# Score products of an attention and feed-forward kernel: two tiles in every even slot instead of one in every slot

**Profiler page.** One profiled execution on the slowest core, in us unless ns is written; L12 is line 12 of the kernel. 1 busy time (PEld: TensorE's weight loads), 2 busy tenths in 40 slices (PEclk: granted clock), 3 DMA queues, 4 the chain that ended last, 5 costly groups with the idle time before them and its releaser, 6 DMA issues.

```text
span 2942.0 us, 53754 instructions; the slowest of 8 cores (2928.2 to 2942.0 us)
## 1 busy us (share of the span) xinstructions
PE 2813.3 (96%) x18247; PEld 1323.8 (45%) x18434; DVE 2370.1 (81%) x4028; ACT 1676.0 (57%) x1966; POOL 413.8 (14%) x1096
## 2 busy tenths in 40 slices
PE   4899999999978999999999999999999999999997
PEld 1444444444433444444444444444444444444443
DVE  2588888888747888888889888888888888888884
ACT  2788889989965455554554544444444444444442
POOL 3111111111001111111111111111111111111110
PEclk9999999999988999999999999999999999999998
DMA  8998867777746333333333332332332332332322
GB/s 157 199 242 229 233 167 211 201 188 206 190 136 167 73 82 72 87 82 76 83 85 74 80 80 71 76 80 72 75 81 72 76 80 71 76 80 71 76 69 58
DMA packets 547871, 337.07 MB, mean 115 GB/s; under 512 B 476560, under 2 KB 490896, under 8 KB 544656
## 3 DMA queue, kind: packets, MB, share of 16 engines
q1 hardware_dynamic: 496352, 217.69, 30.9%
q10 hardware_dynamic: 31744, 75.51, 8.9%
q0 software_dynamic: 19504, 40.42, 6.3%
HBM read 198.25 MB, written 76.55 MB: 93 GB/s over the span
## 4 chain that ended last, share of the span: by engine, by line
PE 87%; ACT 5%; DMA 3%; issue 3%; DVE 1%; ACTq 0%; POOL 0%; SPq 0%; DVEq 0%; POOLq 0%
PE pH L581 30%; PE pF L655 30%; PE pj L470 11%; PE pY L636 7%; PE pj L481 6%; DMA xs<-x 1%; PE pS L497 1%; PE pO L509 1%; PE pG L565 1%; DMA wst<-w1T 1%; PE pX L449 1%; ACT kT L683 1%; ACT kT L682 1%; ACT qT L683 1%; ACT qT L682 1%
## 5 line engine op out<-in xcount | busy, mean ns | idle before, releaser
L581 PE MATMUL pH<-w,uT 128*128 128x512 fp8e4 x4096 | 969.6, 380 | 4.7 <-DVE hb L1052 3.2
L655 PE MATMUL pF<-w,gT 128*128 128x512 fp8e4 x4096 | 968.6, 380 | 4.3 <-DMA gT<-gq 2.3
L781 ACT ACTIVATE hb<-hb 128x512 f32<-128x512 f32 x512 | 320.6, 626 | 981.0 <-DVE hb L1052 980.2
L655 PEld LDWEIGHTS pF<-w,gT 128*128 128x128 bf16 x4096 | 401.5, 98 | 490.5 <-issue 9.7
L581 PEld LDWEIGHTS pH<-w,uT 128*128 128x128 bf16 x4096 | 401.1, 98 | 490.5 <-issue 11.5
L470 PE MATMUL pj<-tT,wq 128*128 128x512 bf16 x1928 | 466.9, 384 | 26.3 <-issue 14.1
L1052 DVE SCALAR_TENSOR_TENSOR hb<-pH,two,b1b 128x512 f32<-128x512 f32 x512 | 380.8, 744 | 116.1 <-PE pH L581 109.0
L1057 DVE TENSOR_REDUCE gm<-hb 128x1 f32<-128x512 f32 x512 | 346.9, 678 | 17.8 <-ACT hb L781 16.8
L829 ACT ACTIVATE gq<-gq,mmag 128x1024 bf16<-128x1024 f16 x256 | 289.7, 1133 | 4.9 <-DVE gq L1073 4.9
L470 PEld LDWEIGHTS pj<-tT,wq 128*128 128x128 bf16 x2048 | 188.9, 99 | 229.7 <-issue 31.2
L481 PE MATMUL pj<-wq,tT 128*128 128x512 bf16 x1021 | 235.7, 381 | 11.3 <-ACT qT L683 7.4
(11 more groups left out here) (120 smaller groups left out, 2899.4 us busy)
## 6 DMA issues: line engine op xcount, KB each, us to landing
wst<-w1T ACTq DMA_DIRECT2D x64, 512.0 KB, 6.9
wst<-w2T ACTq DMA_DIRECT2D x64, 512.0 KB, 6.4
xs<-x POOLq DMA_DIRECT2D x120, 256.0 KB, 7.0
xb<-x SPq DMA_DIRECT2D x60, 512.0 KB
out<-fb SPq DMA_DIRECT2D x60, 512.0 KB
vscr<-vn SPq DMA_DIRECT2D x128, 128.0 KB, 6.5
vh<-vscr SPq DMA_DIRECT2D x120, 128.0 KB, 7.2
oscr<-oT SPq DMA_DIRECT2D x15, 1024.0 KB, 9.1
```

The lines of the kernel that those rows point to most:

```text
L581: ins = t.matmul(pH[:, n % 3, :], uT[b % 2][:, et, :], w1[:, ch, et, :], start=(et == 0), stop=(et == 7))
L655: ins = t.matmul(pF[:, 512 * half:512 * half + 512], gT[c % 2][:, kt, :], w2[:, kt, 512 * half:512 * half + 512], start=(kt == 0), stop=(k ...
L781: s.activation(hb[:, 512 * c:512 * c + 512], hb[:, 512 * c:512 * c + 512], ACT.Gelu).then_inc(SM["gE"], 1)
```

**Old kernel.**

| | before |
|---|---|
| time, median of 3 (lowest, highest) | 3100.25 us (2945.04, 3288.82) |
| profiled execution: its time | 2943.57 us |
| profiled execution: span of its slowest core | 2942.0 us |
| TensorE matmul busy | 2813.3 us (96%) |
| VectorE busy | 2370.1 us (81%) |
| ScalarE busy | 1676.0 us (57%) |
| from 660 to 760 us: TensorE, VectorE, ScalarE busy | 97.01, 84.40, 91.36 us of 100 |
| L497, the score products (TensorE matmul) | 3840, median 184 ns each, from 101.9 to 851.2 us |

**Reference program.**

```python
x = x + _layernorm(attn(_layernorm(x)))     # 16 heads of 64, softmax over heads
x = x + _layernorm(ffn(_layernorm(x)))      # 1024 -> 4096 -> 1024, quantized

# attn
qkv = x @ Wqkv.T + bqkv                     # q, k, v: (n, h, l, d)
energy = einsum('nqhd,nkhd->nhqk', q, k)
attention = softmax(energy / sqrt(e), axis=-1)
out = einsum('nhql,nlhd->nqhd', attention, v) @ Wo.T + bo

# ffn: bitlinear twice, with gelu between
xq = act_quant(rmsnorm(x)); wq = weight_quant(w)   # wq is -1, 0 or 1 times a scale
h = einsum('bsd,fd->bsf', xq, wq) + b
```

**Change tried.** The body of `scores` is left as it is. It is called for two tiles in each even slot and for none in an odd one: in slot s for the tiles s - 4 and s - 3. LAG_S is 4, nt is 64.

```diff
             for s in range(nt):
-                if s >= LAG_S:
+                if s >= LAG_S and s % 2 == 0:
                     scores(s - LAG_S)
+                    scores(s - LAG_S + 1)
                 if s == nt - 2:
                     y_half(0, 0)
                 proj_qk(s, 0)
```

**After the run.** The edit cost 0.57% of the run time.

The changed kernel is slower, by a little and beyond doubt: its time is 1.0057 times that of the kernel before, 95% interval 1.0042 to 1.0073, which is about 17 us of 2945 (0.0057 x 2945 = 16.8). The prediction had 2942 us. The chip has a second, slower state that falls on some executions of either kernel; the ratio leaves these out, while the plain medians (3005.4 us against 2945.62 us, 8 runs each) don't. The profiled execution took 2958.68 us, and the one of before 2943.57 us.

What follows compares the result with a forecast made beforehand. With TensorE almost always at work in the attention stage, 30 gaps of 0.25 us gave 7.5 us at most, of which 12 pairs kept 3 us: from 2945 to 2942 us, 8 times in 10 between 2930 and 2960 us.

Steps and rivals of the forecast that it cites:

- wherever they stand: Attention stage, TensorE: the 64 small score products of one tile take 0.66 us in any position; none is added or removed.
- The expected gain: TensorE's 0.25 us standstill between score products and projection goes 30 times: 7.5 us at most, 3 us kept by 12 pairs.
- The waits on ScalarE: Later attention slots: an odd slot coming 0.9 us early waits about 0.77 us for ScalarE's eviction; about 18 pairs keep nothing.
- 0.13 us of room: Later slots: ScalarE's eviction of the first projection ends at 711.73 us, the fourth projection, taking that bank, starts about 711.86 us.
- one of 18: Later stretch of the attention stage: about 18 pairs each have an odd slot waiting about 0.77 us on ScalarE.
- The strongest way to the slow side: Attention slots: even slots don't get back the 0.77 us odd ones wait; 18 times, 14 us longer, 2959 us.

**Why the prediction was wrong.**

**The small loss came from late code, which the sum had no term for.** The prediction put the products at 0.66 us a tile "wherever they stand". That step failed. Two tiles back to back are 256 instructions of TensorE in 1.27 us, as many as one packet of its code holds (151 packets for 38,659 records), and where a block of code ended inside such a pair, the next often wasn't there yet: TensorE stood still for 14 to 19 us a core inside the score products, where the kernel before had no stop at all; elsewhere in its slots that one had two to four stops on each of the six cores with complete records, of up to 2.5 us. In the changed kernel all 50 stops inside the products on these six cores begin where a block of 256 ends, and end 1.1 to 1.6 us after the next packet landed. With the second tile's products moved behind the third projection of the same slot and nothing else changed, these stops were gone, and the kernel took 0.9996 times the time of before, against 1.0057 for the change. With half as many score instructions (32 products of 64 columns a tile in place of 64 of 32) the pairs cost nothing to be seen (0.9966 with pairs and with one tile a slot). This is the main cause of the measured 17 us, with the clock that fell in its train. What stays open is why the packets came so late. The pair alone doesn't explain it: the blocks whose end brought a stop had lasted 1.3 to 9.4 us, and on one core the longest stop, 3.9 us, came behind a block of 7.0 us whose follower began to move 1.8 us after its end. Load on the DMA engines is a part: in one run without most of the weight loads the stops came to 6 to 13 us a core, on each less than the least of any core with them.

The Trainium skill, "Runtime: NRT & Kernel Launch", section "Instruction fetch mechanics", says that the sequencers fetch their code themselves in blocks of 16 KiB, 256 instructions, and that crossing into a new block is mostly hidden. The trace agrees with the size (16.4 KB, 256 records) and, as long as a block lasts 9 us or more as in the slots of the kernel before, nearly with the second as well, with two to four stops on a core; where blocks end inside a burst of 256 instructions in 1.27 us it isn't hidden, and stops of up to 4.7 us show.

**The expected gain wasn't there.** The prediction counted 0.25 us between the scores and the next projection, 30 times, 7.5 us at most and 3 us kept. That gap was an artefact of the record. It was read from a core of which 18,247 of 18,434 matmuls are in the trace; the row behind the gap has x7 where eight matmuls are issued, so a missing record looked like idle time. Core 1 of the same execution, whose record is complete, has no gap (timeline of the kernel before, TensorE, from 308 us):

```profile
308.14 0.66 PE L497 MATMUL pS<-kT,qT 72*32 72x32 bf16 x64
308.73 1.90 PE L470 MATMUL pj<-tT,wq 128*128 128x512 bf16 x8
```

So pairing had nothing to win at all.

**The waits on ScalarE were near in size, wrong in number, and cost nothing in sum.** The forecast was 0.77 us in an odd slot of the later stretch; one measured 0.72 us. That match is in part luck. It rests on 0.13 us of room between the end of ScalarE's eviction and the fourth projection, and there was none: in the changed kernel, too, the projection that had waited 0.72 us starts 0.15 us after its eviction ends, so that 0.13 us is the way from one to the other, and the fourth projection of the slot that was read had already waited. In the slot behind it the same row, again with 15 matmuls on record, is 0.18 us shorter (timeline of the kernel before, its slowest core):

```profile
709.96 3.80 PE L470 MATMUL pj<-tT,wq 128*128 128x512 bf16 x15
...
722.74 3.62 PE L470 MATMUL pj<-tT,wq 128*128 128x512 bf16 x15
```

And the wait was not one of 18. Ahead of the q and k projections core 1 waits for ScalarE six times in the changed kernel, 5.2 us in all, against seven times and 4.0 us before. All its waits for ScalarE came to 12.9 us before and 12.2 us after. The strongest way to the slow side that the prediction named, 14 us of such waits and 2959 us, has nearly the measured number and the wrong mechanism: with the slots as unequal as in the change but the two tiles apart, nothing was lost (0.9996, interval 0.9984 to 1.0007).

**The clock was left out.** During or after stops of 3.5 and 3.9 us inside an otherwise full stretch the granted clock fell; on core 1 three stretches of 100 us that had read 1.00 read 0.97, 0.98 and 0.98, some 6 us of work beside the stops themselves.

The trace of before held the warning. After the last slot the kernel computes the raw scores of four tiles in a row, 512 instructions, and stood still there for 2.6 us without a semaphore, again where a block of 256 ends (groups by line, core 1 of the kernel before, 860 to 900 us):

```profile
L525 PE MATMUL pS<-kT,qT 72*32 72x32 bf16 x128 | 1.4, 181 | 2.6 <-issue 2.6
```

**What to carry to other kernels.**

Count instructions as well as time: where a block of code ends inside a long burst of very short instructions, the next can be late. Here it paid to keep bursts of tiny matmuls apart, with long ones between them: 128 instructions in a row cost nothing to be seen, and 256 cost 0.57%. An idle time put down to "issue" in the middle of a uniform row of instructions is worth a look at the queue that brings the code. Before a small repeated gap is priced, see whether the row behind it has all its instructions, and read the same place on another core. And before a short distance between two instructions is taken for room, see whether it is the time that a release always takes.

**What the runs showed of the hardware.**

Code comes by DMA packets like data (151 of 16.4 KB), and how late it is depends on the load: with the DMA share down from 0.83 and 0.76 to 0.45 and 0.50 the stops inside the bursts shrank from 18.3 to 11.0 us on core 1, and from 14 to 19 to 6 to 13 us over all cores. Where TensorE had stopped inside the bursts, it went on 1.1 to 1.6 us after the packet's landing. And after a stop of 3.5 us the clock fell to 0.79 as the mean of 8 us, while after one of 2.26 us it stayed at 1.00; in the kernel before, none of the stretches of 100 us compared here read under 1.00.
